# A causal attention and experts layer: other unit kinds in the last head, other places for its side work, and earlier loads and scatters

**Trace summary.** The page is one execution under the profiler, slowest core; times in us unless marked ns, Lnnn a source line. Parts: engine busy times, 40 slices in busy tenths (PEclk is TensorE's granted clock), DMA queues, the critical chain, the costliest instruction groups (busy, mean ns, idle before and its releaser), DMA issues. The chain is left out here.

```text
span 1922.8 us, 39426 instructions
## 1 busy us (share of the span) xinstructions
PE 1870.5 (97%) x8656; PEld 1441.3 (75%) x8657; DVE 1506.5 (78%) x3497; ACT 1415.9 (74%) x2790; POOL 1406.0 (73%) x1214
## 2 busy tenths in 40 slices
PE   6999999999999999999999999999998989999997
PEld 5788777777777777777777777777756767888875
DVE  6454466898999989999999998999957956666664
ACT  4333322999999999999999999999972235555554
POOL 5111113899999999999999999999948846666665
PEclk9999999999999999999999999999999999999998
DMA  8577767542423424234242342423217756556553
GB/s 274 199 245 257 270 221 235 143 106 63 107 74 77 106 63 110 71 78 104 63 111 70 79 103 63 119 63 83 77 41 230 251 178 122 103 104 108 104 98 65
DMA packets 119242, 242.14 MB, mean 126 GB/s; under 512 B 17632, under 2 KB 54368, under 8 KB 112896
## 3 DMA queue, kind: packets, MB, share of 16 engines
q1 hardware_dynamic: 101120, 205.84, 36.7%
q0 software_dynamic: 18080, 35.81, 10.2%
HBM read 139.28 MB, written 104.21 MB: 127 GB/s over the span
## 5 line engine op out<-in xcount | busy, mean ns | idle before, releaser
L1175 POOL TENSOR_TENSOR probs_lo<-probs,probs_hi 128x512 fp32r<-128x512 f32 x812 | 1020.2, 1300 | 79.4 <-ACT probs L1210 76.4
L1209 ACT ACTIVATE probs_hi<-s_ps 128x512 fp32r<-128x512 f32 x967 | 680.9, 704 | 26.1 <-DVE s_ps L1282 22.2
L1210 ACT ACTIVATE probs<-s_ps 128x512 f32<-128x512 f32 x933 | 637.5, 702 | 10.2 <-DVE s_ps L1282 6.6
L1261 DVE TENSOR_REDUCE m_part<-m_ps 128x1 f32<-128x512 f32 x744 | 477.8, 682 | 3.0
L1518 PE MATMUL s_ps<-q_st,k_st 100*128 100x512 f32 (+3 forms) x880 | 310.5, 385 | 1.1 <-DMA q_st<-m_rows 0.8
L1502 PE MATMUL m_ps<-k_st,q_st 98*128 98x512 f32 (+2 forms) x840 | 291.1, 382 | 1.3 <-DVE v_raw L776 0.8
L1537 PE MATMUL o_ps<-probs_hi,v_split 128*96 128x512 f32 (+3 forms) x741 | 272.4, 375 | 1.7 <-POOL probs_lo L1175 1.7
L1538 PE MATMUL o_ps<-probs_lo,v_split 128*96 128x512 f32 (+3 forms) x741 | 273.8, 371 | 0.0
L1258 DVE CUSTOM_DVE_ANT_0 m_ps<-m_ps,mask_row 128x128 f32<-128x128 f32 x496 | 244.4, 493 | 16.4 <-PE m_ps L1502 7.8
L1518 PEld LDWEIGHTS s_ps<-q_st,k_st 100*128 100x128 f32 x880 | 162.9, 190 | 61.3 <-ACT probs L1210 22.0
L623 POOL TENSOR_TENSOR v_rows<-v_raw,v_rows 128x512 fp32r<-128x512 f32 x32 | 41.3, 1294 | 228.9 <-ACT v_rows L679 228.9
(11 more groups left out here) (236 smaller groups left out, 3728.3 us busy)
## 6 DMA issues: line engine op xcount, KB each, us to landing
v_d<-v_rows SPq DMA_DIRECT2D x7, 3072.0 KB, 9.4
v_split<-v_d SPq DMA_DIRECT2D x22, 768.0 KB, 8.3
k_st<-k_hi_d SPq DMA_DIRECT2D x44, 256.0 KB
q_st<-q_hi_d SPq DMA_DIRECT2D x44, 256.0 KB
xn_d<-xs SPq DMA_DIRECT2D x8, 1024.0 KB, 11.8
q_hi_d<-qk_hi SPq DMA_DIRECT2D x32, 256.0 KB, 7.7
q_lo_d<-qk_lo SPq DMA_DIRECT2D x32, 256.0 KB, 7.8
k_hi_d<-qk_hi SPq DMA_DIRECT2D x32, 256.0 KB, 3.5
```

Source lines behind the costliest of these rows:

```text
L1175: nc.gpsimd.tensor_tensor(*low_operands(u), ALU.subtract).then_inc(lo_ready_pool, 1)
L1209: nc.scalar.activation(probs_hi[:, P_SLOT[u]], scores, ACT.Exp, scale=SCALE)
L1210: nc.scalar.activation(scores if kind == "Q" else probs[:, P_SLOT[u]], scores, ACT.Exp, scale=SCALE).then_inc(p_ready, 1)
L1261: V.tensor_reduce(top, scores, AX.X, ALU.max).then_inc(m_taken, 1)
```

**Starting point.**

| | before |
|---|---|
| time, median of 3 | 1926.42 us (1925.46 to 1926.46) |
| profiled execution, its own time | 1924.57 us |
| its span | 1922.8 us, 39426 instructions |
| PE, DVE, ACT, POOL busy | 1870.5 (97%), 1506.5 (78%), 1415.9 (74%), 1406.0 (73%) us |
| score 15 of the last head starts | 1417.36 |
| a whole unit and a score, start to start | 1.09 us (1416.90 to 1417.99) |
| a split unit and a score, start to start | 0.70 us (1437.11 to 1437.81) |
| last matmul of the output stage ends | 1552.67 |

**Reference program.**

```python
xn = layernorm(x)
q, k, v = (xn @ W + b for W, b in ...)            # 16 heads of 32
scores = q @ k.T / sqrt(32) + alibi[head] * distances   # causal
ctx = softmax(scores) @ v
attn = ctx @ Wo + bo
topw, topi = top_k(softmax(rmsnorm(xn) * norm_w @ router_w.T), 2)   # of 8 experts, topw scaled to sum 1
y = sum over the two experts e of topw * (silu(xn @ gate_w[e]) * (xn @ up_w[e])) @ down_w[e]
out = x + attn + 4 * y
```

**Patch.** The last head has 21 whole units in place of 28, and its other 13 are "Q" (low part on VectorE) where 6 were "P" (GpSimd). The low part of Wo goes from GpSimd at unit 24 to VectorE at unit 22, its high parts from units 11 to 17 to units 3 to 6, the pieces of the token lists start at unit 1, and the first inverses go from unit 4 to unit 16. GpSimd waits for score unit 22 before the scatters (and, as before, for the token lists). The sums of output unit 1 are loaded in the last head, those of 2 and 3 right at the start of the output stage, and the inverses of the second sequence are made in unit 3 in place of unit 0.

```diff
@@ -132,7 +132,8 @@
 P_RING = 9
 
 
-LAST_WHOLE = [u for u in range(NS) if u not in (21, 23, 25, 27, 29, 30)]
+SCATTER_FROM = 22
+LAST_WHOLE = (*range(15), 17, 20, 23, 26, 29, 32)
 P_SLOT = [*range(8), *range(9), *range(8), *range(9)]
 assert len(P_SLOT) == NS
 M_BUFS, S_BUFS = 3, 3
@@ -155,7 +156,7 @@
 
 ATTEND = {engine: attend_order(engine) for engine in ORDERS}
 
-LAST_KIND = "".join("PW"[u in LAST_WHOLE] for u in range(NS))
+LAST_KIND = "".join("QW"[u in LAST_WHOLE] for u in range(NS))
 LAST_LAG = 4
 
 
@@ -171,6 +172,8 @@
     for u in range(NS + LAST_LAG + 4):
         if u < NS:
             order.append(("S", u, 0))
+        if 0 < u <= NS and LAST_KIND[u - 1] == "Q":
+            order.append(("D", u - 1, 0))
         while waiting["L"] and (waiting["L"][0][2] or waiting["L"][0][1] < u):
             order.append(waiting["L"].pop(0))
         if u >= NS:
@@ -370,6 +373,7 @@
                 used = project(nc, sb, ps, sem, locals())
 
                 sums_first = at("sums_first", q_slot[0] + 4 * S - 4 * G * UW, [P, G, UW], F32)
+                sums_second = at("sums_second", k_slot[0] + 4 * S, [P, G, UW], F32)
                 lo_first = at("lo_first", q_slot[0] + 4 * S - 4 * G * UW, [P, G, UW], F32R)
                 hi_first = at("hi_first", values_at, [P, G, UW], F32R)
                 attend(nc, sb, ps, sem, locals())
@@ -1004,7 +1008,8 @@
     wo_hi_ready, wo_lo_ready, ctx_ready, hi_ready, lo_ready = (
         t[name] for name in ("wo_hi_ready", "wo_lo_ready", "ctx_ready", "hi_ready", "lo_ready"))
     tokens_placed = t["tokens_placed"]
-    sums_first, hi_first, lo_first, sums_loaded = (t[name] for name in ("sums_first", "hi_first", "lo_first", "sums_loaded"))
+    sums_first, sums_second, hi_first, lo_first, sums_loaded = (
+        t[name] for name in ("sums_first", "sums_second", "hi_first", "lo_first", "sums_loaded"))
     k_ones, q_ones, st_loaded, v_loaded, m_placed = t["k_ones"], t["q_ones"], t["st_loaded"], t["v_loaded"], t["m_placed"]
     m_scored, m_taken, max_held, m_rows_ready = t["m_scored"], t["m_taken"], t["max_held"], t["m_rows_ready"]
     with ExitStack() as ctx:
@@ -1102,7 +1107,7 @@
                     if kind == "O" and (before or not back):
                         store_context(n - back, u)
 
-                    if (kind, u, back) == ("O", QCS - 1, 1):
+                    if (kind, u, back) == (("O", QCS - 1, 1) if maxima else ("O", 1, 0)):
                         if load_ahead:
                             if before:
                                 sp.wait_ge(pv_done, PV_START + NS * n)
@@ -1146,6 +1151,8 @@
 
                 sp.wait_ge(o_added, 2 + QCS * (NH - 1))
                 sp.dma_start(sums_first, t["ctx_d"][0:D, 0:UW].rearrange("(g p) n -> p g n", p=P)).then_inc(sums_loaded[0], 16)
+                sp.wait_ge(tokens_placed, 1)
+                sp.dma_start(sums_second, t["ctx_d"][0:D, UW:2 * UW].rearrange("(g p) n -> p g n", p=P)).then_inc(sums_loaded[1], 16)
 
             step_n(0, 0, before=False)
 
@@ -1178,18 +1185,13 @@
                 for kind, u, back in (LAST_ATTEND if is_last(n) else ATTEND)["POOL"]:
                     if kind == "L" and (before or not back):
                         low_part(n - back, u)
-                    if is_last(n) and (kind, u) == ("S", 24):
-                        split_wo()
-
-            def split_wo():
-                pool.wait_ge(wo_hi_ready, G)
-                nc.gpsimd.tensor_tensor(t["wo_lo"], t["wo_raw"], t["wo_hi"].bitcast(F32), ALU.subtract).then_inc(wo_lo_ready, 1)
 
             step_n(0, before=False)
             with nc.gpsimd.Fori(0, LOOPS) as i:
                 for k in range(1, HEADS_RING + 1):
                     step_n(HEADS_RING * i + k)
             step_n(NH - 1)
+            pool.wait_ge(s_ready, NS * (NH - 1) + SCATTER_FROM + 1)
 
         @block.scalar
         def _(act):
@@ -1230,13 +1232,13 @@
                         weights(n, u)
                     if kind == "O" and (before or not back):
                         take_sums(n - back, u)
-                    if is_last(n) and kind == "S" and u == 6:
+                    if is_last(n) and kind == "S" and u == 1:
                         share_weights()
                     if is_last(n) and kind == "S" and u == 31:
                         act.wait_ge(ctx_ready, 1)
                         nc.scalar.activation(hi_first, sums_first, ACT.Copy).then_inc(hi_ready, 1)
-                    if is_last(n) and kind == "S" and 10 <= u < 10 + 2 * G and u % 2:
-                        high_wo((u - 10) // 2)
+                    if is_last(n) and kind == "S" and 3 <= u < 3 + G:
+                        high_wo(u - 3)
 
             step_n(0, before=False)
             with nc.scalar.Fori(1, NH - 1) as n:
@@ -1464,7 +1466,7 @@
                         maxima_rows(n + 1)
                     if pieces and kind == "S":
 
-                        for _ in range((u >= 3) + (u >= 8) + (u >= 13)):
+                        for _ in range((u > 0) + (u > 0 and u != 4) + (u > 0 and not s_diagonals(u) and u != 4)):
                             next(pieces, None)
                         if u == 29:
                             dve.wait_ge(sums_loaded[0], 16)
@@ -1473,9 +1475,12 @@
                         if u == 33:
                             dve.wait_ge(hi_ready, 1)
                             V.tensor_tensor(lo_first, sums_first, hi_first.bitcast(F32), ALU.subtract).then_inc(lo_ready, 1)
-                        if u == 4:
+                        if u == 16:
                             first_inverses()
-                        if u == 5:
+                        if u == 22:
+                            dve.wait_ge(wo_hi_ready, G)
+                            V.tensor_tensor(t["wo_lo"], t["wo_raw"], t["wo_hi"].bitcast(F32), ALU.subtract).then_inc(wo_lo_ready, 1)
+                        if u == 1:
                             spread_matrix()
                 if pieces:
                     for _ in pieces:
@@ -1566,7 +1571,7 @@
                 if maxima:
                     pe.wait_ge(st_loaded[r1], 16 * ST_DMAS * st_round)
                 for kind, u, back in (ATTEND if maxima else LAST_ATTEND)["PE"]:
-                    if not maxima and (kind, u) == ("S", 9):
+                    if not maxima and (kind, u) == ("S", 6):
                         count_tokens()
                     if not maxima and (kind, u) == ("S", 27):
                         spread_first()
@@ -1602,7 +1607,7 @@
         t[name] for name in ("o_added", "ctx_stored", "gu_loaded", "inv_stored", "inv_loaded", "tokens_placed"))
     wo_hi_ready, wo_lo_ready, ctx_ready, hi_ready, lo_ready = (
         t[name] for name in ("wo_hi_ready", "wo_lo_ready", "ctx_ready", "hi_ready", "lo_ready"))
-    hi_first, lo_first, sums_loaded = (t[name] for name in ("hi_first", "lo_first", "sums_loaded"))
+    sums_second, hi_first, lo_first, sums_loaded = (t[name] for name in ("sums_second", "hi_first", "lo_first", "sums_loaded"))
     KH = KD // 2
     BATCH_UNITS = NU // B
     assert NU == 2 * E
@@ -1636,6 +1641,9 @@
         taken = sem(ctx, "taken")
         block = t["block"]
 
+        def sums_of(u):
+            return sums_second if u == 1 else sums[:, u % 2]
+
         def half(w, u):
 
             return w[:, u // 2, u % 2 * KH:(u % 2 + 1) * KH, :].rearrange("p k f -> p (k f)")
@@ -1660,9 +1668,11 @@
                 sp.dma_start(w_down[:, e], t["down_w"][e].rearrange("(k p) n -> p k n", p=P)).then_inc(w_down_loaded[e], 16)
 
 
-            load_sums(1)
+            sp.dma_start(bo_row[:, :], t["bo"].partition_broadcast(P)).then_inc(bo_loaded, 16)
             load_x(0)
-            sp.dma_start(bo_row[:, :], t["bo"].partition_broadcast(P)).then_inc(bo_loaded, 16)
+            load_sums(2)
+            sp.wait_ge(sums_loaded[1], 16)
+            load_sums(3)
             for p in range(2):
                 sp.wait_ge(ctx_stored[p], 32 + 32 * NH * QCS // 2)
             sp.dma_start(inv, inverse_rows(t["weight_sums_d"][H:NH, :])).then_inc(weight_sums_loaded, 16)
@@ -1681,7 +1691,7 @@
                     sp.dma_start(inv_st[at:at + H, :].bitcast(F32), t["inverse_d"][part, H:NH, :]).then_inc(inv_loaded, 16)
 
             for u in range(NU):
-                if u < NU - 2:
+                if 2 <= u < NU - 2:
                     sp.wait_ge(lo_ready, u + 1)
                     load_sums(u + 2)
                 if u == NU - 2:
@@ -1691,9 +1701,9 @@
                         load_down(e)
                 sp.wait_ge(taken, 2 * TPU + TPU * (u + 1))
                 sp.dma_start(x_rows(t["out"], u), xb[:, u % X_RING]).then_inc(stored[u % X_RING], 16)
-                if u == 0:
+                if u == 3:
                     store_inverses()
-                if u == 1:
+                if u == 4:
                     load_inverses()
                 if u + X_RING - 1 < NU:
                     sp.wait_ge(stored[(u - 1) % X_RING], 16 * ((u + X_RING - 1) // X_RING + 1))
@@ -1735,7 +1745,9 @@
```

(14 more changed lines are left out.)

**Forecast.** TensorE was taken to bound the last head, busy 40.97 of 43.70 us. Gains of 2 (last head), 6 (output stage) and 5 us (experts) sum to 13 us, giving 1913 us, range 1907 to 1920.

**Effect.** The kernel needs nearly the same time, 0.35% less.

| | before | with the change |
|---|---|---|
| time, median | 1926.46 us (5 runs, 1925.46 to 1928.71) | 1919.0 us (5 runs, 1918.08 to 1920.47) |
| ratio | | 0.9965, 95% interval 0.9953 to 0.9977 |
| profiled execution, its own time / its span | 1924.57 / 1922.8 us | 1919.0 / 1917.1 us |

The account below looks back on a forecast made before the run.

Parts of the forecast that it names:

- the last head: Last attention head: cheaper split products and a removed TensorE wait, less new VectorE stalls, net 2 us won.
- the start of the output stage: First output units: loading sums ahead, moving the last inverses and putting the low part before the bias win 6 us.
- the start of the experts: Experts' first tiles: row lists ready sooner shrink the 5.86 us wait and slow transposes behind it; 5 us won.
- the head start: Scatters start at score unit 22, at 1425.4 instead of 1441.2, so row lists are ready 15 to 16 us sooner.
- the old gap: Output stage: TensorE's 4.88 us wait for the second loaded unit of context; 0.5 us was kept after the change.
- cheaper products: Last head: seven units go from whole to split products, 1.09 against 0.70 us with a score; 2.7 us less.
- an old wait: Last head: TensorE's wait behind GpSimd's split of Wo goes as that split moves away; 1.66 us less.
- new stalls: Last head: VectorE takes Wo's split, 13 low parts and the first inverses, delaying freed score banks; 2.5 us charged.

**Why the prediction was right or wrong.**

The forecast was a gain of 13 us, from three terms: 2 in the last head, 6 at the start of the output stage, 5 at the start of the experts. The kernel became 7.5 us faster (1926.46 to 1919.0 us). The direction held, and the range up to 1920 us by 1.0 us. One of the three terms had the wrong sign, so the range held with little to spare and not because the sum was right.

**Main cause of the gain: the earlier scatters.** GpSimd's first scatter of the token lists starts 30.2 us behind the first waiting score matmul of the last head instead of 41.3 us, so the gathered rows of the first tiles lie ready when the output stage ends. The time from the last output matmul to the first expert matmul fell from 8.48 to 2.35 us, 6.1 us where 5 were forecast. The mechanism was right; the head start was 11.1 us and not the 15 to 16 us forecast, which was still enough. With the scatters held until score unit 32 instead of 22, and nothing else changed, that time was 12.06 us and the whole kernel 1929.11 us, 0.2% slower than before: without the early start the rest of the change wins nothing. The shorter output stage, 103.43 us there too, then only lengthens the wait behind it, which is also why the later start cost 9.7 us, more than the 6.1 us. That early scatters alone, in the kernel before, would win as much was not tried.

Scatters beside the output stage's VectorE work also take longer, often 1.97 instead of 0.97 us; those are the ones that start beside a VectorE operation with two inputs in SBUF, as at 1481.93 (1.96 us), and not beside one that reads PSUM, as at 1484.28 (0.97 us). The Trainium skill, "SBUF — State Buffer", section "SBUF: two separate sides", says that a VectorE operation with two SBUF inputs and a GpSimd operation that reads SBUF exclude each other at the port pair that they share, for the whole of the operation; the rows agree with that.

**The output stage: right mechanism, mis-sized, 3.8 us instead of 6.** Units 0 to 2 took 20.7 instead of 27.3 us, 6.6 us less, as forecast: the wait ahead of output unit 2 fell from 4.88 to 0.99 us and the slow group behind it is gone (3.60 to 2.15 us for eight matmuls). But the last inverses, moved to unit 3, cost there: a wait of 1.21 us and a slow group of 3.68 us, 2.8 us in all (units 3 to 15 took 82.72 instead of 79.93 us). The prediction put no price on the new place; it only kept 0.5 us of the old gap. With the inverses back in unit 0 and the sums still loaded ahead, the stage took 107.29 us, as before (107.20), so the move is needed for the gain. It is not shown to be all of it: 1.62 us of the gap in that kernel is VectorE waiting for the weight sums, whose load the change puts behind two others. With the inverses moved and the sums of unit 1 loaded late, the stage took 104.20 against 103.44 us. Most of the gap was VectorE's order of work, not the load of unit 1's sums; what the low part of unit 1 ahead of the bias adds was not tried alone.

**The last head: the step that failed.** The forecast was 2 us less: 2.7 us for cheaper products and 1.66 us of an old wait, against 2.5 us of new stalls. The head became 1.7 us longer (45.64 to 47.32 us; 48.03 to 48.72 us in three more kernels with the same code for it, at a lower granted clock). The old wait did go. The mis-sized terms are the other two. The stalls: TensorE's idle time grew by 4.6 us, from 1.97 to 6.55 us, of which six waits for VectorE are 6.3 us, 2.52 us behind the first inverses alone and 0.99, 0.87, 0.84, 0.74 and 0.37 us elsewhere. The inverses stand ahead of the low part of unit 15, and unit 18's scores need the bank that this low part frees. The products: with the 28 whole units put back alone, TensorE was busy 42.35 us against 40.77 at the same granted clock of 1.00, so its busy time fell by 1.6 us with the seven cheaper products and not by 2.7. With the 28 whole units units 15 and 16 have no low part: the head took 44.12 us, 3.2 us less than with 21 and 1.5 us less than before, and 3.1 of the 3.2 us lie ahead of unit 18 (21.58 us against 24.63 to 24.69 in four traces). The removal of whole units, with the inverses where the change has them, thus made the last head longer and worked against the gain. Averages hid it: VectorE is busy 35.65 of 47.32 us with the change, which looked like room, and TensorE waited for it six times.

Also seen: moving the pieces is no simple cure. With the first inverses at unit 4 the head was 1.2 us shorter; with Wo's split also moved, to unit 10, it was 1.6 us longer than with the change, as an addition of sums came late, TensorE waited 2.75 us, and the granted clock of the first half was 0.94. The best head tried is the one with 28 whole units, but its kernel time, 1917.5 us (ratio 0.9958, interval 0.9946 to 0.9970), is not clear of the change's 0.9965. What a mix between 21 and 28 would give was not tried.

**What to carry to other kernels.**

Room on an engine is not read from its busy share: look at what stands behind the moved piece in program order and at who needs that. Here a piece of 2.5 us made TensorE wait 2.52 us, as the operation behind it frees one of three buffers; moved to another full place it still cost 1.0 us in two waits. A serial chain such as the scatters is worth starting early when its result is what the next stage waits for, and shortening the stage in front of it pays only if the chain ends earlier too: here a start about 13 us later cost 9.7 us and took the gain of the shorter stage with it. A piece moved out of a gap takes its price along, so the new place is priced by rows as carefully as the old one.

**What the runs showed of the hardware.**

- A GpSimd operation on two SBUF tensors (4.54 us) made VectorE's eight scans beside it last 5.43 us; with the change they take 1.13 us. The Trainium skill, "SBUF — State Buffer", section "SBUF: two separate sides", states an exclusive lock on the port pair between a GpSimd operation and a VectorE operation with two SBUF inputs; the trace agrees.
- A short wait can cost more in clock than in time, and not always: behind the wait of 1.21 us in output unit 5 eight matmuls took 3.68 us instead of 2.13, and behind a wait of 1.28 us at the same place, in the kernel with the first inverses at unit 4, they took 2.15 us. The same holds for the 2.52 us ahead of unit 18: behind it the second half of the head took 22.63 us at a granted clock of 1.00 in the trace of the change, and 23.35 to 24.09 us at 0.87 to 0.93 in three kernels whose head has the same code but for when the scatters or one load start.
